# Later map loads held back, a batch norm vector and a pair of products moved, half a score block put ahead

## The edit

Four edits. SyncE waits for the second map before it issues the loads of the third to fifth. The two small batch norm operations on VectorE move from behind the second and third score block to behind the seventh and eighth. The first half of score block 0 is issued ahead of the adjacency's products, with a wait for two of the query splits instead of three. In the stage of the second map's attention, the first pair of products for the fifth map moves from behind the sixth block's attention to between the seventh score block and its attention.

```diff
             for b in range(1, XSLOTS):
                 sp.dma_start(x_sb[:, b, :], x[b]).then_inc(x_loaded[b], 16)
+                if b == 1:
+                    sp.wait_ge(x_loaded[1], 16)
...
-                if t == 1:
-                    dve.tensor_tensor(bn_diff[:, :], vec[:, BT:BT + 1], vec[:, MEAN:MEAN + 1],
-                                      ALU.subtract).then_inc(bn_chain, 1)
-                if t == 2:
-                    dve.wait_ge(bn_chain, 3)
-                    dve.tensor_tensor(bn_part[:, :], bn_diff[:, :], bn_scale[:, :], ALU.mult).then_inc(bn_chain, 1)
...
+                if t == 6:
+                    dve.tensor_tensor(bn_diff[:, :], vec[:, BT:BT + 1], vec[:, MEAN:MEAN + 1],
+                                      ALU.subtract).then_inc(bn_chain, 1)
                 if t == 7:
+                    dve.wait_ge(bn_chain, 3)
+                    dve.tensor_tensor(bn_part[:, :], bn_diff[:, :], bn_scale[:, :], ALU.mult).then_inc(bn_chain, 1)
                     first_recip(5)
...
-            def scores(b, k):
-                if k == 0 and b < PROJECTED:
-                    pe.wait_ge(q_split, 4 * b + (3 if b == 0 else 4))
+            def scores(b, k, halves=(0, 1)):
+                if k == 0 and 1 <= b < PROJECTED:
+                    pe.wait_ge(q_split, 4 * b + 4)
...
-                for cols in HALVES:
-                    done = pe.matmul(score_ps[:, k % 2, cols], rows, q_side(b, 1)[:, cols],
+                for h in halves:
+                    if (b, k) == (0, 0):
+                        pe.wait_ge(q_split, h + 2)
+                    done = pe.matmul(score_ps[:, k % 2, HALVES[h]], rows, q_side(b, 1)[:, HALVES[h]],
                                      start=True, stop=True)
-                done.then_inc(scores_done, 1)
+                if halves[-1] == 1:
+                    done.then_inc(scores_done, 1)
...
             keep_warm(WARM[1])
+            scores(0, 0, (0,))
...
             for t in range(START_SLOTS):
-                scores(t // NB, t % NB)
+                scores(t // NB, t % NB, (1,) if t == 0 else (0, 1))
...
+                    if s == 1 and k == 6:
+                        values_adj_queries(s + 3, 0)
                     attend(s, k)
+                    if s == 1 and k == 5:
+                        continue
```

## What the kernel has to compute

```python
x_q = jnp.einsum('dc,bcn->bnd', wq, x)
x_k = jnp.einsum('dc,bcn->bdn', wq, x)
energy = jnp.einsum('bnd,bdm->bnm', x_q, x_k)
attn = jax.nn.softmax(energy, axis=-1)
attn = attn / (EPS + attn.sum(axis=1, keepdims=True))
x_v = jnp.einsum('dc,bcn->bdn', wv, x) + bv[None, :, None]
x_r = jnp.einsum('bdn,bnm->bdm', x_v, attn)
t = jnp.einsum('dc,bcn->bdn', wt, x - x_r) + bt[None, :, None]
t = (t - bn_mean[None, :, None]) * jax.lax.rsqrt(bn_var + BN_EPS)[None, :, None]
t = t * gamma[None, :, None] + beta[None, :, None]
y = x + jax.nn.relu(t)
x = _layernorm(x + y, axis=-1)
```

## The kernel as it stood

| what | value |
|---|---|
| median time of 3 runs | 368.15 us (367.85 to 421.88) |
| the profiled execution's own time, its span | 368.31 us, 366.8 us |
| TensorE matmuls busy | 353.7 us (96%) |
| VectorE busy | 284.1 us (77%) |
| ScalarE busy | 239.1 us (65%) |
| GpSimd busy | 160.0 us (44%) |
| chain that ended last | PE 87%, DMA 3%, DVE 2%, issue 2%, POOL 2% |
| granted TensorE clock, mean of the slowest core | 0.992 of full speed |

### One profiled run, no edit

The page is one execution under the profiler, slowest core; times in us unless marked ns, Lnnn a source line. Parts: engine busy times, 40 slices in busy tenths (PEclk is TensorE's granted clock), DMA queues, the critical chain, the costliest instruction groups (busy, mean ns, idle before and its releaser), DMA issues.

```text
span 366.8 us, 8389 instructions; the slowest of 8 cores (365.4 to 366.8 us)
## 1 busy us (share of the span) xinstructions
PE 353.7 (96%) x2759; PEld 337.9 (92%) x2759; DVE 284.1 (77%) x565; ACT 239.1 (65%) x378; POOL 160.0 (44%) x143
## 2 busy tenths in 40 slices
PE   7899999999999999999999999999999999999990
PEld 6699999999999999999999999999999999999990
DVE  2977976678878887787878888787888878898664
ACT  5687677766667586766758586676858666575410
POOL 1525515643555534355553434555443445331541
PEclk9999999999999999999999999999999999999996
DMA  3600014064463726546461555547264553622112
GB/s 83 218 4 2 1 56 145 31 193 122 176 145 144 167 94 189 152 151 144 171 172 68 183 158 170 119 168 177 80 191 134 181 108 127 162 117 58 60 59 115
DMA packets 28412, 45.78 MB, mean 125 GB/s; under 512 B 3152, under 2 KB 20560, under 8 KB 28368
## 3 DMA queue, kind: packets, MB, share of 16 engines
q1 hardware_dynamic: 28224, 44.97, 40.9%
q10 hardware_dynamic: 144, 0.26, 0.2%
HBM read 26.08 MB, written 19.14 MB: 123 GB/s over the span
## 4 chain that ended last, share of the span: by engine, by line
PE 87%; DMA 3%; DVE 2%; issue 2%; POOL 2%; ACT 1%; DVEq 0%; POOLq 0%; SPq 0%; ACTq 0%
PE att_ps L917 58%; PE score_ps L872 15%; PE turn_ps L906 4%; PE turn_ps L908 4%; PE turn_ps L907 4%; DMA x_sb<-x 3%; POOL x_lo L352 1%; DVE neg_max L622 1%; POOL vt L359 1%; DVE queries L601 0%; DVE last_stats L721 0%; ACT probs L491 0%; PE turn_ps L891 0%; PE turn_ps L892 0%; PE turn_ps L890 0%
## 5 line engine op out<-in xcount | busy, mean ns | idle before, releaser
L917 PEld LDWEIGHTS att_ps<-values,probs 128*128 128x128 f32 x2048 | 247.7, 191 | 12.2 <-issue 1.9
L917 PE MATMUL att_ps<-values,probs 128*128 128x129 f32 x2048 | 249.4, 274 | 1.1 <-POOL values L366 0.8
L491 ACT ACTIVATE probs<-score_ps,neg_max 128x1024 f32<-128x1024 f32 x128 | 142.6, 1114 | 97.9 <-DVE neg_max L622 97.6
L622 DVE TENSOR_REDUCE neg_max<-score_ps 128x1 f32<-128x1024 f32 x128 | 155.8, 1218 | 29.3 <-PE score_ps L872 27.8
L872 PE MATMUL score_ps<-queries 96*128 96x512 f32 x256 | 86.1, 419 | 0.9 <-ACT probs L491 0.9
L382 POOL TENSOR_TENSOR y_sb<-y_sb,x_sb 128x1024 f32<-128x1024 f32 x15 | 35.6, 2375 | 83.5 <-ACT y_sb L501 82.9
L352 POOL TENSOR_TENSOR x_lo<-x_sb,x_hi 128x1024 fp32r<-128x1024 f32 x15 | 35.4, 2363 | 64.8 <-ACT x_hi L450 64.6
L359 POOL TENSOR_TENSOR vt<-vt,value_bias 128x512 f32<-128x512 f32 x32 | 40.8, 1275 | 11.4 <-ACT vt L461 11.4
L674 DVE SCALAR_TENSOR_TENSOR pre<-att_ps,col_inv,vt 128x128 f32<-128x128 f32 x128 | 37.6, 345 | 6.1 <-DVE col_inv L665 2.6
L872 PEld LDWEIGHTS score_ps<-queries 96*128 96x128 f32 x256 | 40.0, 190 | 1.8 <-issue 1.3
L375 POOL TENSOR_TENSOR values<-vt,values 128x256 f32<-128x256 f32 (+1 forms) x45 | 33.6, 760 | 6.2 <-DVE values L655 6.2
(11 more groups left out here) (89 smaller groups left out, 208.4 us busy)
## 6 DMA issues: line engine op xcount, KB each, us to landing
x_sb<-x SPq DMA_DIRECT2D x15, 512.0 KB, 4.0
out<-y_sb SPq DMA_DIRECT2D x15, 512.0 KB, 2.7
shuffle<-squares SPq DMA_DIRECT2D x14, 512.0 KB, 4.4
shuffled<-shuffle SPq DMA_DIRECT2D x56, 128.0 KB, 3.1
q_stage<-q_shuffle SPq DMA_DIRECT2D x39, 128.0 KB, 4.2
queries<-q_shuffle SPq DMA_DIRECT2D x39, 128.0 KB, 4.0
q_shuffle<-q_parts SPq DMA_DIRECT2D x13, 256.0 KB, 2.1
x_sb<-x SPq DMA_DIRECT2D x2, 256.0 KB, 3.8
```

The lines of the kernel that those rows point to most:

```text
L491: act.activation(to, score, ACT.Exp, bias=neg_max[:, p, k:k + 1], accum_out=row_sum[:, p, k:k + 1]).then_inc(exp_done, 1)
L622: dve.tensor_reduce(neg_max[:, b % 2, k:k + 1], score_ps[:, k % 2, :], AX.X, ALU.max, negate=True).then_inc(max_done, 1)
L917: done = pe.matmul(att_ps[:, (b * NO + g) % 2, at:at + VW], probs[:, b % 2, i, j * P:(j + 1) * P], values[:, b % 2, i, :], start=(i == 0 a ...
```

## Forecast, written ahead of the run

The prediction took TensorE as the bound, busy 353.7 of 366.8 us. Its terms, +0.3, +0.1 and -0.5 us, summed to about -0.1 us; it forecast 367.9 us, range 366.6 to 369.2 us.

## Timing with the edit

The edit hardly moved the run time (+0.25%).

The changed kernel takes 368.89 us (median of 9 runs, 368.69 to 369.30), the kernel before 368.09 us (median of 9, 367.69 to 421.88). Some executions of most of these kernels, like the one of 421.88 us, show a lower granted clock on some of the cores and are far longer; they stand in the medians, which they raise by up to 0.14 us, and are left out of every ratio, interval and mean span. The ratio is 1.0025 with a 95% interval of 1.0015 to 1.0036: slower by 0.8 us, small but clear of noise. In the profiled executions the spans of the 8 cores have a mean of 366.9 us after and 365.8 us before, 1.1 us more on average; the slowest core alone moved less (367.3 us against 366.8 us), as before it was one core that stood out. Over all executions on record the mean span of the 8 cores is 366.88 us after (9 executions) and 365.94 us before (30), 0.94 us more.

What follows compares the result with a forecast made beforehand.

Steps and rivals of the forecast that it cites:

- The step that failed: First batch norm operation, held 0.98 us under GpSimd's subtraction: moving it was to save some 0.85 us on VectorE.
- The hold applied too widely: First stretch: GpSimd's earlier subtraction was to hold VectorE's low part or query split for 1 to 2.4 us.
- The term of +0.3 us: Second maximum and its exponential delayed about 1.1 us by the held operation, mostly hidden by TensorE's 0.8 us wait.
- the way to 370.3 us: Strongest way to slower: GpSimd's subtraction starts just before the low part, holding it 2.4 us and the first products.
- The loads: Second map asked for alone lands near 10.4 us, so the first scaled values wait up to 0.8 us less.
- The half score block: Some 0.2 us put before the adjacency's products, which feed the low part: +0.1 us net.
- The pair: Near 64 us, TensorE's wait for the fifth map's low part should vanish behind the score block: -0.47 us.

## Afterwards

### Why the prediction was wrong, and where it held

The change made the kernel 0.8 us slower (368.09 to 368.89 us, ratio 1.0025, interval 1.0015 to 1.0036). The prediction gave 367.9 us, no change or a trace faster, with a range of 366.6 to 369.2 us. The time lies in the range, but the direction is wrong. The figure of 367.9 us was also 0.1 to 0.2 us under what its own sum gives (368.15 us less 0.1 us).

**The main cause.** The second batch norm operation, one column wide with two inputs in SBUF, was moved to a place where GpSimd runs a subtraction of two SBUF tensors (2.39 us). It ends only when that subtraction ends: it lasts 1.25 to 1.27 us on all 8 cores, where it took 0.13 to 0.16 us at its old place. Behind it on VectorE stands the maximum of the ninth score block, and TensorE loses 1.19 us there (mean of 8 cores, read off the starts of its weight loads). With the two operations put back and all else changed the kernel took 367.79 us, 1.1 us less; with the two moved and nothing else, 369.39 us, 1.2 us more than the kernel before beside it (368.21 us); with the second one written with one tensor input, in its new place, it lasted 0.20 us and the kernel took 367.98 us. The 0.2 us between 367.79 and 367.98 us are not taken apart.

**The step that failed.** The prediction read the hold correctly from the first operation, which took 0.98 us and ended with GpSimd's subtraction, and counted the move as a saving of 0.85 us on VectorE. It put the cost at the new place at nothing, without a look at what GpSimd runs there. The trace of before shows it: the third map's subtraction runs from 27.57 to 29.96 us, and the place behind the eighth maximum is at 28.64 us. A saving of 0.85 us seen on one core (on five of eight cores the first operation took under 0.2 us) was traded for a loss of 1.1 us on all. Little of it was TensorE's to gain: from the first products with the low part to the second map's first products it took 17.55 us on the core with the hold of 0.98 us and 16.89 to 16.92 us on the four cores whose operation took 0.14 us, and the longer wait for the first scaled values on that core (0.8 instead of 0.2 us) makes up 0.6 us of the difference.

**The hold applied too widely.** It was said that any two-input operation of VectorE stands still under GpSimd's, so that the earlier subtraction would hold the weights' low part or the query split by 1 to 2.4 us, net +0.3 us. Both do run under it in the changed kernel, and take their usual 0.29 and 0.69 us: they read one input from PSUM. The term of +0.3 us measured nothing: no hold shows in these rows, and the way to 370.3 us that was built on one did not open. This too could be read before. The timeline of another core of before (core 7), whose second map came early, has the low part in the middle of the subtraction:

```profile
10.28 2.38 POOL L352 TENSOR_TENSOR x_lo<-x_sb,x_hi 128x1024 fp32r<-128x1024 f32 x1
...
10.67 0.29 DVE L634 TENSOR_TENSOR w_lo<-att_ps,w_hi 128x128 fp32r<-128x128 f32 x1 [0.61 <-ACT value_bias L532]
```

It took 0.29 us there, as on every core. The Trainium skill, SBUF — State Buffer, section "Who interferes with whom", says that a VectorE instruction with two SBUF inputs contends with a GpSimd instruction that reads SBUF, that one with at most one SBUF input does not unless it runs in a 2-port mode, and that the port pair they share is an exclusive lock. All these rows agree with it, the 1.26 us as well as the 0.29 and the 0.20 us.

**The loads.** The second map, asked for ahead of the others, was forecast to land near 10.4 us. It was rounded at 8.70 to 10.16 us over the 8 cores, so it came no later than that; but in the kernel before it was rounded at 8.89 to 12.34 us, early on several cores already. The forecast worth of up to 0.8 us was too high: the wait of 0.8 us for the first scaled values was that of one core in one execution, other cores of the same execution waited 0.2 to 0.5 us, and with the loads changed every core waited 0.2 us. The loads held back alone gave 368.05 us against 368.10 us (ratio 0.9992, interval 0.9982 to 1.0002), no difference clear of noise.

**The half score block.** Forecast as +0.1 us net. The stretch from the adjacency's transpose to the first products with the low part grew by 0.3 us (3.85 to 4.02 us in the kernels with it, 3.53 to 3.72 us without; TensorE waits 0.36 to 0.39 us for the low part where it waited 0.15 us or less), and little of it is hidden: with loads, pair and half block changed the kernel took 367.79 us, with loads and pair alone 367.54 us. The recorded ratios of these two (0.9984 and 0.9986) do not tell them apart; the mean spans of the 8 cores over all executions (365.67 and 365.43 us) and the traces do. The mechanism was right, the size less than half of the 0.24 to 0.3 us that these show.

**The pair.** Forecast as -0.47 us, and the mechanism and size hold: the stretch is 0.47 us shorter in the changed kernel, and the pair moved alone gave 367.51 us against 368.10 us (ratio 0.9985, interval 0.9975 to 0.9996), of which the trace places 0.47 us.

Added up from the single measurements: -0.6 us for the pair, -0.05 for the loads, +0.25 for the half block and +1.1 for the batch norm operations make +0.7 us, beside +0.8 us measured. By the mean spans over all executions it is -0.51, -0.07, +0.24 and +1.21, together +0.87 us, beside +0.94 us.

### What to carry to other kernels

When a small operation is moved because another engine holds it, look up what that engine runs at the new place, as the same hold can wait there; better, write the operation so that it cannot be held (here one tensor input and a per-partition scalar instead of two tensors: 1.26 us to 0.20 us). Look at all cores before a wait is counted: one that a single core shows in one execution is worth little, one that all eight show (the 0.47 us at the pair) is worth nearly its whole length. An engine at 77% busy still has places where a microsecond goes straight to the end of the kernel.

### What the runs showed of the hardware

A held operation lasts as long as GpSimd's has left, however small it is: with one element per partition it took 0.13 to 0.16 us free, and 0.47, 0.65, 0.98 and 1.26 us where GpSimd had that much left of a two-input operation in SBUF. Under such a GpSimd operation VectorE's row maximum from PSUM (1.19 to 1.23 us), a reciprocal of one column in SBUF (0.17 us) and two-input operations with one input in PSUM (0.29 and 0.69 us) took what they take without it. That it is both inputs in SBUF that matter is shown by the one-input form and by these rows; a wide operation with both inputs in SBUF under GpSimd was not tried.
